# Attention: the eighth tile of exponentials of a round goes to a second total by accumulating DMA, and outputs are divided in place

**Trace summary.** How to read it: one execution, slowest core, us unless ns; L and a number is a source line. 1 busy time by engine, 2 the same in 40 slices (tenths; PEclk the granted TensorE clock), 3 DMA queues, 4 the chain that set the end, 5 groups by cost and what they waited for, 6 DMA issues and landing times. The chain is left out here.

```text
span 2703.7 us, 37313 instructions
## 1 busy us (share of the span) xinstructions
PE 2454.1 (91%) x12550; PEld 1191.3 (44%) x12553; DVE 2245.5 (83%) x1747; ACT 2029.6 (75%) x2263; POOL 253.4 (9%) x234
## 2 busy tenths in 40 slices
PE   6999999979999994999999999999999995949695
PEld 3555555545555541333333333333333332733272
DVE  3799999989999996889998888999898995270486
ACT  3788888868788874888878898888888882448376
POOL 1122121231212103100000000000000001001000
PEclk9999999989999996999999999999999997979898
DMA  4343333323333334545564545454544441038000
GB/s 179 117 163 117 128 141 138 129 106 128 144 135 128 113 132 102 168 114 125 121 174 122 121 116 129 110 133 112 134 112 122 111 109 47 1 144 187 1 1 31
DMA packets 153380, 313.87 MB, mean 116 GB/s; under 512 B 15296, under 2 KB 15552, under 8 KB 151744
## 3 DMA queue, kind: packets, MB, share of 16 engines
q1 hardware_dynamic: 151728, 304.46, 38.9%
q0 software_dynamic: 1568, 8.39, 0.9%
HBM read 197.32 MB, written 115.47 MB: 116 GB/s over the span
## 5 line engine op out<-in xcount | busy, mean ns | idle before, releaser
L802 ACT ACTIVATE a_pr<-a_sps 128x1024 f32<-128x1024 f32 x1024 | 992.5, 1023 | 180.8 <-PE a_sps L695 149.7
L847 DVE TENSOR_TENSOR a_total<-a_pr,a_total 128x2048 f32<-128x2048 f32 x440 | 1014.0, 2305 | 93.5 <-ACT a_pr L802 50.1
L383 ACT ACTIVATE c_copied<-c_sps 128x1024 bf16<-128x1024 f32 x640 | 630.5, 1025 | 197.6 <-PE c_sps L442 139.2
L695 PE MATMUL a_sps<-a_qs,a_ks 98*128 98x512 f32 x2048 | 619.0, 424 | 30.7 <-DMA a_ks<-keys_low 18.2
L695 PEld LDWEIGHTS a_sps<-a_qs,a_ks 98*128 98x128 f32 x2048 | 347.0, 189 | 509.9 <-ACT a_pr L802 438.5
L708 PE MATMUL a_ops<-a_pr,a_v 128*32 128x512 f32 x4096 | 548.0, 607 | 0.1
L480 DVE TENSOR_REDUCE c_direct<-c_sps 128x2 f32<-128x1024 f32 x384 | 464.9, 1221 | 50.5 <-PE c_sps L442 49.2
L489 DVE TENSOR_TENSOR c_top<-c_copied,c_top 128x2048 bf16<-128x2048 bf16 x300 | 365.2, 1217 | 2.0 <-ACT c_copied L383 0.7
L442 PE MATMUL c_sps<-c_kh,context_qh 32*128 32x512 f32 x2048 | 318.7, 504 | 36.8 <-DVE c_direct L480 22.0
L416 PE MATMUL c_pps<-context_parts,context_wk 128*128 128x512 f32 x1152 | 335.4, 418 | 18.0 <-DVE c_kl L474 11.5
L422 PE MATMUL c_pps<-context_wv,context_parts 128*128 128x512 f32 x1152 | 336.1, 419 | 0.0
(11 more groups left out here) (199 smaller groups left out, 1431.8 us busy)
## 6 DMA issues: line engine op xcount, KB each, us to landing
a_ks<-keys_high SPq DMA_DIRECT2D x256, 256.0 KB, 3.8
keys_high<-c_kh SPq DMA_DIRECT2D x32, 1024.0 KB, 4.4
keys_low<-c_kl SPq DMA_DIRECT2D x32, 1024.0 KB, 6.7
values<-c_vs SPq DMA_DIRECT2D x32, 1024.0 KB, 8.1
a_ks<-keys_low SPq DMA_DIRECT2D x128, 256.0 KB, 4.5
a_v<-values SPq DMA_DIRECT2D x128, 256.0 KB, 2.7
context_cx<-in_context SPq DMA_DIRECT2D x32, 768.0 KB, 4.2
a_qs<-queries_high SPq DMA_DIRECT2D x16, 256.0 KB
```

The costliest lines, as they stand in the source:

```text
L383: act.activation(copied[:, a // 2 % 2, a % 2, :], s_ps[SLOTS[s * NS + n]][:, :, :].rearrange("p e k -> p (e k)"), ACT.Copy).then_inc(s_cop ...
L695: last = pe.matmul(s_ps[SLOTS[u]][:, e, :], ks[:, s, j, t * P:(t + 1) * P], qs[:, r, j, :], start=True, stop=True)
L802: act.activation(pr[:, u % NP, :, :], s_ps[SLOTS[u]][:, :, :], ACT.Exp).then_inc(exp_done, 1)
L847: dve.tensor_tensor(to, unit, to, ALU.add).then_inc(summed, 2)
```

**Old kernel.**

| what | value |
|---|---|
| time, median of 3 runs | 2704.95 us (2704.71 to 2706.55) |
| the profiled execution | 2705.51 us, span 2703.7 us |
| busy over the span | PE 2454.1, DVE 2245.5, ACT 2029.6, POOL 253.4 us |
| stretch of this attention | 1061.5 to 2242 us of the span |
| exponentials, L802 | 1024, 1023 ns each |
| sums on VectorE, L847 | 440, 2305 ns each |
| ones matmuls on the eighth tiles, L718 | 512, 66.6 us busy |
| reciprocal, L818 | 8, 3346 ns each |
| 1950 to 2090 us | DMA share 0.49, granted clock 1.00, DVE busy 128.43 of 140 us |
| DMA queue 0 (software) | 8.39 MB, 0.9% of 16 engines' span |

**Task.**

```python
q = x @ Wq.T + bq
k = context @ Wk.T + bk
v = context @ Wv.T + bv
attn = jnp.einsum('bihd,bjhd->bhij', q, k) * SCALE
attn = jax.nn.softmax(attn, axis=-1)
out = jnp.einsum('bhij,bjhd->bihd', attn, v)
return out @ Wo.T + bo
```

**Change tried.** A fifth pair of places in `pr` holds each round's eighth tile alone. `exp_sums` is gone; GpSimd issues one DMA of 1 MB per round, which writes the tile to `last_total` in the group's first round and adds it there in the others. `finish_sums` has eight matmuls where it had four, and comes after tile 5 of the next group's first round, where it came after tile 4. VectorE takes the reciprocal from PSUM, into `total`, and divides within `ot`. The quantiser's two loads of 4 MB are issued by ScalarE in rounds 1 and 23, where GpSimd issued them.

```diff
-        NP = 8
+        PLACES = (0, 1, 2, 3, 0, 1, 2, 4)
+        NP = 2 * (max(PLACES) + 1)
...
+        last_total = m.sb("last_total", [P, J, T])
...
-        FINISH = NP
-        SUMS = BY_PE
+        FINISH = 10
+        SUMS = BY_DMA
+
+        def place(u):
+
+            return 2 * PLACES[u // 2] + u % 2
+
+        def tenant(u):
+
+            return max(v for v in range(-2 * UNITS, u) if place(v % (2 * UNITS)) == place(u))
...
-                pool.wait_ge(s_done, 2 * UNITS)
-                quantiser.load(pool, 0)
-                quantiser.load(pool, 1)
-                quantiser.loaded_all(pool)
+                for n in range(BG):
+                    for i in range(ROUNDS):
+                        at = n * ROUNDS + i
+                        pool.wait_ge(exp_done, (at + 1) * (2 * UNITS))
+                        if i:
+                            pool.wait_ge(gathered, at * 16)
+                        elif n:
+                            pool.wait_ge(den_done, n)
+                        pool.dma_start(last_total[:, :, :].rearrange("p j t -> p (j t)"),
+                                       pr[:, NP - 2:NP, :, :].rearrange("p u e t -> p (u e t)"),
+                                       accum_op=ALU.add if i else ALU.bypass).then_inc(gathered, 16)
+                pool.wait_ge(gathered, BG * ROUNDS * 16)
...
-                def exp_sums(opens):
-
-                    for u in (BY_PE, BY_PE + 1):
-                        for e in range(2):
-                            j = u % PAIRS * 2 + e
-                            last = pe.matmul(d_ps[j * HD:(j + 1) * HD, :], ones[:, 0:HD], pr[:, u % NP, e, :],
-                                             start=opens, stop=False, skip_group_check=True)
-                    last.then_inc(pv_done, 2)
...
-                    pe.wait_ge(summed, (n + 1) * (NCH // 2 * SUMS) + SUM_CREDIT)
-                    for j in range(J):
-                        mm = pe.matmul(d_ps[j * HD:(j + 1) * HD, :], ones[:, 0:HD], total[:, r, j, :],
-                                       start=False, stop=False, skip_group_check=True)
+                    pe.wait_ge(summed, (n + 1) * (ROUNDS * SUMS) + SUM_CREDIT)
+                    pe.wait_ge(gathered, (n + 1) * (ROUNDS * 16))
+                    if not is_group(n, 0):
+                        pe.wait_ge(den_inverted, n)
+                    for opens, part in ((True, total[:, r, :, :]), (False, last_total)):
+                        for j in range(J):
+                            mm = pe.matmul(d_ps[j * HD:(j + 1) * HD, :], ones[:, 0:HD], part[:, j, :],
+                                           start=opens, stop=False, skip_group_check=True)
                     mm.then_inc(den_done, 1)
...
-                    act.activation(ob[:, r, :], o_ps[:, :], ACT.Copy).then_inc(o_copied, 1)
-
-                def take_sums(n):
-                    act.wait_ge(den_done, n + 1)
-                    if n:
-                        act.wait_ge(den_inverted, n)
-                    act.activation(den[:, :], d_ps[:, :], ACT.Copy).then_inc(den_copied, 1)
+                    act.activation(ot[:, n, :], o_ps[:, :], ACT.Copy).then_inc(o_copied, 1)
...
+                        if at == SUM_ROUNDS[i][0] - 2 and u == 3:
+                            quantiser.load(act, i)
...
-                            act.wait_ge(summed, at * SUMS + sums(u - NP + 1))
-                            act.wait_ge(pv_done, at * (2 * UNITS) + (u - NP + 1 + PV_CREDIT))
-                            act.activation(pr[:, u % NP, :, :], s_ps[SLOTS[u]][:, :, :], ACT.Exp).then_inc(exp_done, 1)
+                            if u < BY_DMA:
+                                act.wait_ge(summed, at * SUMS + sums(tenant(u) + 1))
+                            elif at:
+                                act.wait_ge(gathered, at * 16)
+                            act.wait_ge(pv_done, at * (2 * UNITS) + (tenant(u) + 1 + PV_CREDIT))
+                            act.activation(pr[:, place(u), :, :], s_ps[SLOTS[u]][:, :, :], ACT.Exp).then_inc(exp_done, 1)
...
-                    dve.wait_ge(den_copied, n + 1)
-                    dve.reciprocal(inv[:, :], den[:, :]).then_inc(den_inverted, 1)
+
+                    inv = total[:, r, 0, :]
+                    dve.wait_ge(den_done, n + 1)
+                    dve.reciprocal(inv, d_ps[:, :]).then_inc(den_inverted, 1)
                     dve.wait_ge(o_copied, n + 1)
                     dve.wait_ge(den_inverted, n + 1)
-                    dve.tensor_tensor(ob[:, r, :], ob[:, r, :], inv[:, :], ALU.mult).then_inc(divided, 1)
+                    dve.tensor_tensor(ot[:, n, :], ot[:, n, :], inv, ALU.mult).then_inc(divided, 1)
```

More of the change, by code:

```diff
@@ L563, in attend @@
         m = Stage(nc, ctx, "a")
-        NP = 8
+        PLACES = (0, 1, 2, 3, 0, 1, 2, 4)
+        NP = 2 * (max(PLACES) + 1)
         SLOTS = [u % 3 for u in range(2 * UNITS - 1)] + [1]
-        BY_PE = 2 * UNITS - 2
+        BY_DMA = 2 * UNITS - 2
         NU = NCH * UNITS
@@ L575, in attend @@
         total = m.sb("total", [P, 2, J, T])
-        den = m.sb("den", [P, T])
-        inv = m.sb("inv", [P, T])
-        ob = m.sb("ob", [P, 2, T])
+        last_total = m.sb("last_total", [P, J, T])
         bv = m.sb("bv", [P, G])
@@ L587, in attend @@
         s_done, exp_done, pv_done, summed = m.sem("s_done"), m.sem("exp_done"), m.sem("pv_done"), m.sem("summed")
[L588 to L593, removed]
-        FINISH = NP
-        SUMS = BY_PE
+        o_copied, den_done, den_inverted, divided = (
+            m.sem("o_copied"), m.sem("den_done"), m.sem("den_inverted"), m.sem("divided"))
+        gathered = m.sem("gathered")
+        PV_CREDIT = 2 * UNITS
+        SUM_CREDIT = BY_DMA
+        FINISH = 10
[4 more added lines that the diff above has]
+            return max(v for v in range(-2 * UNITS, u) if place(v % (2 * UNITS)) == place(u))
         def sums(n):
             whole, rest = divmod(n, 2 * UNITS)
-            return whole * SUMS + min(rest, BY_PE) + SUM_CREDIT
+            return whole * SUMS + min(rest, BY_DMA) + SUM_CREDIT
         kh_v = kh_d.rearrange("m (j p) n -> m p j n", p=HD)
@@ L707, in values @@
                         rows = slice(j * HD, (j + 1) * HD)
-                        last = pe.matmul(o_ps[rows, :], v[:, s, t, rows], pr[:, u % NP, e, :],
+                        last = pe.matmul(o_ps[rows, :], v[:, s, t, rows], pr[:, place(u), e, :],
                                          start=opens, stop=False, skip_group_check=True)
-                    if u < BY_PE:
-                        last.then_inc(pv_done, 1)
-                def exp_sums(opens):
-                    for u in (BY_PE, BY_PE + 1):
-                        for e in range(2):
-                            j = u % PAIRS * 2 + e
-                            last = pe.matmul(d_ps[j * HD:(j + 1) * HD, :], ones[:, 0:HD], pr[:, u % NP, e, :],
-                                             start=opens, stop=False, skip_group_check=True)
-                    last.then_inc(pv_done, 2)
-                def finish_sums(n, r):
-                    pe.wait_ge(summed, (n + 1) * (NCH // 2 * SUMS) + SUM_CREDIT)
-                    for j in range(J):
-                        mm = pe.matmul(d_ps[j * HD:(j + 1) * HD, :], ones[:, 0:HD], total[:, r, j, :],
-                                       start=False, stop=False, skip_group_check=True)
+                    last.then_inc(pv_done, 1)
+                def finish_sums(n, r):
+                    pe.wait_ge(summed, (n + 1) * (ROUNDS * SUMS) + SUM_CREDIT)
[6 more added lines that the diff above has]
+                                           start=opens, stop=False, skip_group_check=True)
                     mm.then_inc(den_done, 1)
@@ L749, in two_chunks @@
                                 pe.wait_ge(o_copied, n)
-                        if first and u == BY_PE:
-                            if not is_group(n, 0):
-                                pe.wait_ge(den_copied, n)
                         values(u, r, loads, first and u == 0)
                         values(u + 1, r, loads, first and u == 0)
-                        if u == BY_PE:
-                            exp_sums(first)
                         if first and not is_group(n, 0) and u == FINISH:
@@ L775, in _, with take_outputs @@
             def _(act):
-                def take_outputs(n, r):
+                def take_outputs(n):
                     act.wait_ge(pv_done, (n + 1) * NU + PV_CREDIT)
-                    if n >= 2:
-                        act.wait_ge(finished, n - 1)
-                    act.activation(ob[:, r, :], o_ps[:, :], ACT.Copy).then_inc(o_copied, 1)
-                def take_sums(n):
-                    act.wait_ge(den_done, n + 1)
-                    if n:
-                        act.wait_ge(den_inverted, n)
-                    act.activation(den[:, :], d_ps[:, :], ACT.Copy).then_inc(den_copied, 1)
+                    act.activation(ot[:, n, :], o_ps[:, :], ACT.Copy).then_inc(o_copied, 1)
```

(18 more changed lines are left out.)

**Estimate beforehand.** TensorE sets the attention's pace, but VectorE, losing its slack, was to limit the gain to about 30 us; less about 5 us at the end and 3 us for collisions, net 22 us: 2683 us, range 2668 to 2718.

**Outcome.** Run time went up by 0.53%.

The changed kernel takes 2718.4 us (median of 6 runs, 2713.2 to 2726.7) against 2704.8 us of the kernel before (2703.7 to 2706.6): a ratio of 1.0053, with a 95% interval of 1.0034 to 1.0071. It is slower by about 14 us. The profiled execution, 2714.59 us, is one of its faster ones, so the profile shows 9 of these 14 us.

The account below looks back on a forecast made before the run.

Parts of the forecast that it names:

- TensorE's saving: Attention over the context, eighth tile of each of 64 rounds: 0.84 us less per round, 54 us if nothing else bound.
- VectorE's limit: Attention rounds: seven sums take VectorE 16.94 us, so plain groups fall from 144.07 to 139.1 us and quantiser rounds gain nothing.
- The first group: Group 0 of the attention, where ScalarE's weight sums do not load VectorE: 6 us gained.
- The time reached without traffic: Whole kernel: about 30 us gained, less about 5 at the end and 3 for collisions, giving 2683 us.
- The cost of a megabyte: Each round's DMA: some 3 us for a copied megabyte, an estimated 6 with a second stream read.
- dearer rival: Each round's accumulating megabyte takes about 12 us of all 16 DMA engines; kernel near 2,850 us; no chance of its own.
- The end: Very end of the attention: the last total waits for a DMA, about 5 us lost.
- The collisions: Attention: the added DMAs collide with key loads, another 3 us lost.
- milder rival: Attention: 1 us of waiting for keys or values per round eats the gain, near 2,747 us; no chance of its own.

**Why the prediction was wrong.**

The forecast was 2683 us, 22 us faster; the kernel takes 2718.4 us against 2704.8 us, 14 us slower. The main cause is that each round's accumulating megabyte is issued 0.3 us behind the last load of keys, delays that load's landing from about 5 to about 8 us in about half of the rounds, and makes TensorE wait for the keys. The numbers that show it: with the DMAs cut to 64 KB and every wait kept (which leaves out most of the eighth tiles' sums) the kernel took 2683.0 us; with whole DMAs issued 1.3 us later, 2694.2 us.

**TensorE's saving: right.** The forecast took 0.84 us out of every round. A round without a wait fell from 17.84 to 16.96 us.

**VectorE's limit: right for plain groups.** It said that VectorE, at 2.42 us a sum, would let a plain group (one without quantiser work) fall only from 144.1 to 139.1 us, and the quantiser's rounds not at all. With little or later traffic a plain group takes 138.9 us, and the groups with seven quantiser rounds 147.2 to 147.4 us, from 148.1. The first group was overcounted: it gave 0.7 us and not 6. The whole attention shrank by 24.8 us without the traffic (1176.4 to 1151.6 us), where the forecast had about 30 us less 5 at its end.

**The time reached without traffic: in part luck.** The run with the DMAs cut to 64 KB took the very 2683 us of the forecast, but it has hardly any collisions and an end shorter than the changed kernel's, and the forecast came there with 5 us too much in the first group and 3 us taken off for collisions.

**The cost of a megabyte: near.** The forecast had 3 us of all engines for a copy and 6 for an accumulation; measured are 3.3 and 4.8 us. Its dearer rival, 12 us a megabyte and 2,850 us in all, did not come (its 8.3 us for the 49% of a round that the DMA engines were busy before should have been 8.7, of 17.84 us).

**The end: too small.** Forecast were 5 us lost; from the last exponential to the last reciprocal it is 11.8 us instead of 3.6, so 8.2 us. The last DMA, with no other load beside it, still lands only 7 us after its issue, more than the 4.8 us for which one holds the engines. TensorE idles meanwhile, its granted clock falls from 1.00 to 0.50 (the level of 1.2 GHz), and the sixteen last matmuls take 3.7 us, where they took 2.0 us at 1.00 with the DMAs cut to 64 KB.

**The collisions: the step that failed.** The forecast set 3 us for collisions with key loads, without looking at when the keys are issued and by when they are needed. Of the 35 us that the whole traffic costs, some 5 lie at the end, so about 30 stand against these 3. The rows for it were in the trace of the kernel before:

```profile
2001.04 0.38 SPq L641 DMA_DIRECT2D a_ks<-keys_low  x1
...
2008.60 1.19 PE L695 MATMUL a_sps<-a_qs,a_ks 98*128 98x512 f32 x4
...
2009.52 0.79 SPq L641 DMA_DIRECT2D a_ks<-keys_high  x2
...
2017.84 1.94 ACT L802 ACTIVATE a_pr<-a_sps 128x1024 f32<-128x1024 f32 x2 [0.18 <-PE a_sps L695]
...
2018.87 0.38 SPq L641 DMA_DIRECT2D a_ks<-keys_low  x1
```

The low keys issued at 2001.04 us, the last ones of a round, are needed when the first unit of the matmul row at 2008.60 us is done, at about 2009.3 us: 8.3 us after their issue, and 7.5 us once the 0.84 us of sums are gone. They landed in 4.5 us, so some 3 us are spare. And the DMA's trigger, the round's last exponential, the first of the two that start at 2017.84 us, ends at about 2018.8 us, just when the low keys are issued. In the changed kernel low keys issued at 2126.97 us landed after 8.8 us and were needed after 7.4. Scores' matmuls waited 45.4 us for keys and not 18.2, weight loads 46.8 and not 5.7. The forecast's milder rival, 1 us of waiting for keys or values per round, named this mechanism with 2747 us; it came to 2718, about half of that wait, since only about half of the rounds waited. The forecast had it as a way to be wrong, with no chance of its own within the 0.22 for slower.

By the Trainium skill, page "DMA: Bandwidth & Descriptors", section "Queues, rings and completion order", each DMA engine takes turns between the queues that have work, a packet at a time. The trace agrees that a transfer of one queue holds up those of another: keys issued by SyncE 3.1 us into GpSimd's megabyte landed after 7.2 us, those with the engines to themselves after about 4.6 us.

What the other runs exclude: moving the quantiser's second load back near its place gave 2716.1 us, no difference that can be told. The accumulation issued 4.2 us later gave 2719.4 us, for then it meets the next chunk's keys. The same traffic beside the unchanged kernel, where nothing that computes in the attention waits for it, cost 24 us (2729.4 against 2705.1). A copy instead of the accumulation (which leaves out all but a group's last tile of the second total) gave 2689.5 us; it holds the engines for two thirds of the time.

What the later start leaves, 11 us between 2694.2 and 2683.0 us, lies by the profiles in the fourth group, whose first round meets the quantiser's 4 MB (149.5 against 142.7 us), and in the last group with the end (146.4 against 141.0 us).

Open is why, with the same 0.3 us between them, the low keys land late in some rounds and in time in others. The changed kernel's runs spread over 13.5 us, where those with the later start spread over 5.4 us; that this comes from the same chance is argued, not shown. Open is also the part that the size of the pieces has: moved in pieces of 2 KB instead of 8 KB and issued at the same moment, the megabyte left the low keys at 4.6 to 5.6 us, and the kernel took 2692.2 us. GpSimd took 0.4 us longer to issue these DMAs, which can be the reason as well.

**What to carry to other kernels.**

Work moved onto a DMA is free only if it leaves alone the loads that are just in flight: for each periodic load take its time to landing and the time until it is needed, and try the new transfer's start between the issue of one and that of the next. Here a start 1.6 us behind the issue of one load and 6 us ahead of the next turned 14 us slower into 11 us faster; 0.3 us behind the one was too early, and 3.1 us ahead of the next too late. And when an engine that is nearly full loses its slack, compute its own length for the period first: 55 sums of 2.42 us, a copy and a division gave a plain group's new length to 0.2 us.

**What the runs showed of the hardware.**

- An accumulating DMA of 1 MB within SBUF, in 8 KB pieces (one per partition), holds all 16 engines for 4.8 us (11.4% of 2712.8 us by 64); a plain copy of the same for 3.3 us; accumulated in 2 KB pieces for 5.4 us (12.9% of 2690.1 us). Their landings are 9.3, 7.4 and 9.9 us (medians).
- GpSimd takes 0.53 us to issue the copy, 0.85 us the accumulation, 1.26 us the accumulation in 2 KB pieces (medians).
- A load issued while the megabyte is under way also takes longer to issue on its own engine: 1.61 us for two and 1.16 us for one, where 0.79 and 0.38 us are usual.
- While TensorE waited 7.0 us for the last DMA of the changed kernel's attention, its granted clock went from 1.00 to 0.50, and sixteen matmuls took 3.7 us instead of 2.0 us.
